# Second cross-attention: x turned by transposing transfers, queries' products behind the turning of the maxima

**Profile.** How to read it: one execution, slowest core, us unless ns; L and a number is a source line. 1 busy time by engine, 2 the same in 40 slices (tenths; PEclk the granted TensorE clock), 3 DMA queues, 4 the chain that set the end, 5 groups by cost and what they waited for, 6 DMA issues and landing times. The chain is left out here.

```text
span 2098.6 us, 34511 instructions
## 1 busy us (share of the span) xinstructions
PE 1635.3 (78%) x11482; PEld 807.2 (38%) x11498; DVE 1292.7 (62%) x3528; ACT 1060.7 (51%) x1463; POOL 979.1 (47%) x987
## 2 busy tenths in 40 slices
PE   4888888888778888267777776467765877899996
PEld 2222222222245456123333333344432444465664
DVE  2667777777158898246666665454527874455555
ACT  2367766666546698135555555245535652233331
POOL 3144545541347740446777776345524872222222
PEclk8589999999879999668888888689986988999999
DMA  5432343330040000333333330222214433677766
GB/s 104 66 58 51 53 64 67 62 51 2 1 129 1 1 1 1 54 52 52 52 52 52 52 52 14 73 47 54 58 23 150 135 132 92 130 139 141 136 127 256
DMA packets 228031, 148.80 MB, mean 71 GB/s; under 512 B 144796, under 2 KB 212508, under 8 KB 227708
## 3 DMA queue, kind: packets, MB, share of 16 engines
q1 hardware_dynamic: 211156, 127.78, 31.1%
q0 software_dynamic: 6480, 18.23, 2.5%
q10 hardware_dynamic: 10224, 0.59, 0.4%
HBM read 69.94 MB, written 47.55 MB: 56 GB/s over the span
## 5 line engine op out<-in xcount | busy, mean ns | idle before, releaser
L653 ACT ACTIVATE at_pexp<-ps 128x1024 f32<-128x1024 f32 (+3 forms) x480 | 385.4, 825 | 198.9 <-PE ps L890 197.8
L714 DVE TENSOR_REDUCE at_mx<-ps 128x1 f32<-128x512 f32 x512 | 324.1, 684 | 139.7 <-PE ps L897 137.7
L897 PE MATMUL ps<-at_ks,at_qs 48*128 48x512 f16 (+3 forms) x1024 | 288.0, 356 | 91.5 <-DVE at_mx L714 42.3
L890 PE MATMUL ps<-at_qs,at_ks 50*128 50x512 f16 (+4 forms) x1024 | 248.6, 340 | 28.8 <-DMA at_qs<-at_mhl 22.8
L950 PE MATMUL ps<-at_pexp,at_vaug 128*32 128x512 f32 (+4 forms) x2048 | 222.6, 528 | 15.1 <-issue 11.5
L161 PE MATMUL ps<-mo_wall,mo_xw 128*128 x852 | 197.5, 382 | 12.5 <-DMA mo_xw<-mo_xs 10.1
L2322 POOL DMA_INDIRECT mo_yd<-mo_xn,mo_idu x71 | 68.1, 959 | 240.1 <-DVE mo_xn L2583 232.7
L716 DVE CUSTOM_DVE_ANT_0 at_junk<-ps,at_lmask 128x192 bf16<-128x192 f32 x384 | 115.3, 352 | 78.7 <-PE ps L897 78.0
L897 PEld LDWEIGHTS ps<-at_ks,at_qs 48*128 48x128 f16 x1024 | 75.2, 97 | 205.5 <-DVE at_mx L714 121.7
L890 PEld LDWEIGHTS ps<-at_qs,at_ks 50*128 50x128 f16 x1024 | 69.9, 97 | 175.0 <-issue 87.9
L161 PEld LDWEIGHTS ps<-mo_wall,mo_xw 128*128 128x128 f16 x852 | 82.9, 98 | 103.1 <-issue 18.9
(11 more groups left out here) (392 smaller groups left out, 3653.4 us busy)
## 6 DMA issues: line engine op xcount, KB each, us to landing
at_qs<-at_scratch SPq DMA_DIRECT2D x96, 128.0 KB, 6.7
at_ks<-at_scratch SPq DMA_DIRECT2D x96, 128.0 KB, 7.3
at_scratch<-at_qkh SPq DMA_DIRECT2D x64, 128.0 KB, 1.8
at_scratch<-at_qkl SPq DMA_DIRECT2D x64, 128.0 KB, 1.8
mo_wall<-mo_yd SPq DMA_DIRECT2D x16, 512.0 KB, 10.9
x_qs<-x_queries SPq DMA_DIRECT2D x48, 128.0 KB
mo_stage<-in_m_gate SPq DMA_DIRECT2D x9, 512.0 KB, 3.5
mo_stage<-in_m_up SPq DMA_DIRECT2D x9, 512.0 KB, 3.6
```

Source lines behind the costliest of these rows:

```text
L653: last = act.activation(columns(pexp[:, U % 2, hh], at, n, stride, width), columns(banks(r, ST[S % 2], 2), at, n, stride, width), ACT.Exp, ...
L714: last = ve.reduce_max(out, score, AX.X)
L890: return nc.tensor.matmul(banks(r, ST[(b * K + k) % 2], 2)[:, piece.at:piece.at + piece.n], ks[rows, b % 2, h // 2, piece.idx * P:(piece.i ...
L897: return nc.tensor.matmul(banks(r, MX[i % 2])[:, piece.at:piece.at + piece.n], qs[rows, (n // 2) % 2, h // 2, piece.idx * P:(piece.idx + 1 ...
```

**Old kernel.**

| what | value |
|---|---|
| time, median of 3 runs | 2093.7 us (2091.93 to 2098.79) |
| the profiled execution's own time | 2100.66 us |
| its span in the profile | 2098.6 us |
| TensorE busy (matmul) | 1635.3 us, 78% |
| VectorE busy | 1292.7 us, 62% |
| ScalarE busy | 1060.7 us, 51% |
| GpSimd busy | 979.1 us, 47% |
| granted clock of TensorE, mean | 0.891 |

**Task.**

```python
# layer 1, 16 heads of 16, L = 512 rows of x, S = 64 rows of context, 8 batches
xn  = layernorm(x)
q   = (xn @ Wq + bq).reshape(B, L, 16, 16).transpose(0, 2, 1, 3)
k, v = (ctx @ Wk + bk), (ctx @ Wv + bv)        # in heads, as q
w   = softmax(einsum('bhld,bhsd->bhls', q, k) * 16 ** -0.5)
out = einsum('bhls,bhsd->bhld', w, v)          # heads joined again
x   = x + out @ Wo + bo
```

**Patch.** The split halves of x are turned by two transposing transfers on SyncE instead of TensorE and ScalarE; `XT` is gone from both. `Q` moves from offsets -6 and -5 to 3 and 3, which on TensorE is behind `MT` (42) of the batch before, one period being 40, and ahead of `OUT` (85) of the batch two before. `QL` moves to 4, `SAVE` to 15, `MHL` from 43 to 42.

```diff
-CROSS1 = {..., "XS": -18, "XT": (-19, -14), "Q": (-6, -5), "QL": -13, "SAVE": -14, "STACK": 15,
-          "MAX": (31, 35, 37, 38), "MS": 31, "MT": 42, "MHL": 43, "ROWS": 55, ...
+CROSS1 = {..., "XS": -18, "TURN": -17, "Q": (3, 3), "QL": 4, "SAVE": 15, "STACK": 15,
+          "MAX": (31, 35, 37, 38), "MS": 31, "MT": 42, "MHL": 42, "ROWS": 55, ...
...
-        xsplit, xhl = sb("xsplit", [P, 2, NJ, D], F16), sb("xhl", [P, 2, 2, NC, T], F16)
+        xsplit, xhl = sb("xsplit", [P, 2, NJ, D], F16), sb("xhl", [P, 2, 2, NJ, NC, P], F16)
...
-        PE_ORDER = ("MAIN", "MAX", "XT", "Q", "MT", "AV", "TO", "YT", "OUT")
-        RINGS = ((("MAX", "MAIN"), (2, 4)), (("XT", "Q", "MT", "YT"), (0, 1)), (("AV", "TO", "OUT"), (6, 7)))
+        PE_ORDER = ("MAIN", "MAX", "Q", "MT", "AV", "TO", "YT", "OUT")
+        RINGS = ((("MAX", "MAIN"), (2, 4)), (("Q", "MT", "YT"), (0, 1)), (("AV", "TO", "OUT"), (6, 7)))
...
+            def turn_x(b):
+                f = b - AHEAD
+                if f >= 2:
+                    sp.wait_ge(q_done, NC * (f - 1))
+                for q in range(2):
+                    sp.wait_ge(xsplit_ready, 2 * f + q + 1)
+                    sp.dma_start_transpose(xhl[:, b % 2, q].rearrange("p j c t -> p (j c) t"), xsplit[:, q].rearrange("p j c -> p (j c)")).then_inc(xh_in, 16)
...
                 for b, _ in due(t, "ROWS"):
                     rows(b)
+                for b, _ in due(t, "TURN"):
+                    turn_x(b)
                 for b, _ in due(t, "SAVE"):
...
-            def turned_x(b, c):
...
-                act.activation(xhl[:, b % 2, :, c, :], banks(r, bank["XT", b, c]).bitcast(F16).rearrange("p (q t) -> p q t", q=2), ACT.Copy).then_inc(xh_ready, 1)
...
-            def transpose_x(b, c):
...
             def queries(b, m):
-                pe.wait_ge(xh_ready, NC * (b - AHEAD + 1))
+                pe.wait_ge(xh_in, 32 * (b - AHEAD + 1))
```

More of the change, by code:

```diff
@@ L1656, in _ @@
                 ffn_step(n)
-CROSS1 = {"STATS": (-31, -29, -28, -28), "RSTD": -18, "APPLY": -22, "XS": -18, "XT": (-19, -14), "Q": (-6, -5), "QL": -13, "SAVE": -14, "STACK": 15,
-          "MAX": (31, 35, 37, 38), "MS": 31, "MT": 42, "MHL": 43, "ROWS": 55, "MAIN": (46, 46, 48, 50), "EXP": (44, 47, 54, 55),
+CROSS1 = {"STATS": (-31, -29, -28, -28), "RSTD": -18, "APPLY": -22, "XS": -18, "TURN": -17, "Q": (3, 3), "QL": 4, "SAVE": 15, "STACK": 15,
+          "MAX": (31, 35, 37, 38), "MS": 31, "MT": 42, "MHL": 42, "ROWS": 55, "MAIN": (46, 46, 48, 50), "EXP": (44, 47, 54, 55),
           "AV": (49, 53, 55, 57), "OT": (54, 56, 58, 58), "TO": (65, 68, 70, 73), "Y": (70, 70, 70, 71), "YS": (62, 66), "YT": (78, 78),
@@ L1685, in cross1_phase @@
             sem(n) for n in ("w_in", "consts", "ctxh_ready", "ctxl_ready", "vps_done", "v_ready", "ones_in", "zeroed"))
-        (xsplit_ready, xt_done, xh_ready, q_done, q_ready, ql_ready, saved, mxs_ready, mx_read, msplit_ready, mt_done, mhl_ready, rows_in) = (
-            sem(n) for n in ("xsplit_ready", "xt_done", "xh_ready", "q_done", "q_ready", "ql_ready", "saved", "mxs_ready", "mx_read", "msplit_ready",
+        (xsplit_ready, xh_in, q_done, q_ready, ql_ready, saved, mxs_ready, mx_read, msplit_ready, mt_done, mhl_ready, rows_in) = (
+            sem(n) for n in ("xsplit_ready", "xh_in", "q_done", "q_ready", "ql_ready", "saved", "mxs_ready", "mx_read", "msplit_ready",
                              "mt_done", "mhl_ready", "rows_in"))
@@ L1698, in stacked_by @@
             return 16 * (6 + 8 * (b // 2))
-        FRONT = ("STATS", "RSTD", "APPLY", "XS", "XT", "Q", "QL", "SAVE")
+        FRONT = ("STATS", "RSTD", "APPLY", "XS", "TURN", "Q", "QL", "SAVE")
         def due(t, kind):
@@ L1705, in due @@
                     if rest == 0 and (AHEAD if kind in FRONT else 0) <= b < nb]
-        PE_ORDER = ("MAIN", "MAX", "XT", "Q", "MT", "AV", "TO", "YT", "OUT")
-        RINGS = ((("MAX", "MAIN"), (2, 4)), (("XT", "Q", "MT", "YT"), (0, 1)), (("AV", "TO", "OUT"), (6, 7)))
-        reader = {"MAX": (mx_read, NJ), "MAIN": (exp_done, 4), "XT": (xh_ready, NC), "Q": (q_ready, NC), "MT": (mhl_ready, 1), "YT": (yh_ready, NC),
+        PE_ORDER = ("MAIN", "MAX", "Q", "MT", "AV", "TO", "YT", "OUT")
+        RINGS = ((("MAX", "MAIN"), (2, 4)), (("Q", "MT", "YT"), (0, 1)), (("AV", "TO", "OUT"), (6, 7)))
+        reader = {"MAX": (mx_read, NJ), "MAIN": (exp_done, 4), "Q": (q_ready, NC), "MT": (mhl_ready, 1), "YT": (yh_ready, NC),
                   "AV": (ot_ready, 4), "TO": (y_ready, NJ), "OUT": (out_read, 2)}
@@ L1792, in split_x @@
                 if f:
-                    pool.wait_ge(xt_done, NC * f)
+                    pool.wait_ge(xh_in, 32 * f)
                 pool.tensor_copy(xsplit[:, 0], norm.xn[:]).then_inc(xsplit_ready, 1)
@@ L1891, in _ @@
                     exps(b, k)
-                for b, c in due(t, "XT"):
-                    turned_x(b, c)
                 for b, m in due(t, "Q"):
@@ L1999, in emptied @@
                     pe.wait_ge(reader[kind][0], reader[kind][1] * f + i + 1)
-            def transpose_x(b, c):
[L2002 to L2008, removed]
             def queries(b, m):
-                pe.wait_ge(xh_ready, NC * (b - AHEAD + 1))
+                pe.wait_ge(xh_in, 32 * (b - AHEAD + 1))
                 emptied(("Q", b, m))
-                product(nc, banks(r, bank["Q", b, m]), [(w, part[:, c, :]) for w, c, part in three("q", m * P, (m + 1) * P, xhl[:, b % 2, 0], xhl[:, b % 2, 1])]).then_inc(q_done, 1)
+                product(nc, banks(r, bank["Q", b, m]), [(w, part[:, :, c, :]) for w, c, part in three("q", m * P, (m + 1) * P, xhl[:, b % 2, 0], xhl[:, b % 2, 1])]).then_inc(q_done, 1)
             def maxima(b, j):
@@ L2078, in _ @@
                     maxima(b, j)
-                for b, c in due(t, "XT"):
-                    transpose_x(b, c)
                 for b, m in due(t, "Q"):
```

**Forecast.** No engine was full; a chain through all of them set a 24.95 us period. Six periods slower by about 2.7 us (16 us), about 5 back in the first, about 4 more in the last: +15 us, 2109 us, range 2092 to 2119.

**Outcome.** Slower: a run takes 1.1% more time than it did.

The changed kernel takes 2122.32 us in the median of 4 runs (2121.01 to 2123.33), the kernel before 2093.58 us (median of 4, 2091.93 to 2098.79). The ratio is 1.0108 with a 95% interval of 1.0077 to 1.0139: slower by 0.8 to 1.4%. The profiled executions differ by 22.0 us in span (2120.6 against 2098.6). The two medians alone are 28.7 us apart, a ratio of 1.0137 inside that interval: the four runs of the kernel before lie low, as 19 later runs of it had a median of 2100.2 us, beside which 2122.32 us is 1.0105.

The account below looks back on a forecast made before the run.

Parts of the forecast that it names:

- The chain: Moved queries ahead of the output product delay GpSimd's bias, low halves, store and stack to 1418.8, 4.2 us past the maxima's start.
- 1.5 us was to come back: Behind the maxima's start, about 1.5 us a period returns, as query products and low halves leave the maxima; an estimate.
- The first and the last interval: First period loses its wait, about 5 us back; the last, which now has queries, pays about 4 us more.
- a period grows by about 2.7 us: Stack 4.2 us late for the maxima, about 1.5 us back behind them; six periods carrying queries give 16 us.
- 6.2 us more: Time the stack's transfers need after the low halves' store lands near 1412.6, ending at 1418.8.
- Two links: Low halves on GpSimd take 2.12 us after the bias, to 1410.1; their store then lands near 1412.6.
- the slack of the stack: In the kernel before, stack bytes moved by 1410.0 and maxima start at about 1414.6: 4.6 us of slack.
- the base: The stage's period in the kernel before, taken as 24.95 us between two turnings of x.
- The other side: Bias and stack stay hidden; each period loses about 1 us, the first another 5: 2083 us. Faster by over 0.3%: 0.14.

**Why the prediction was right in its way and short in its size.**

The main cause of the loss is the order of two operations on GpSimd: the bias of the batch two before stood ahead of the low halves of the queries. With the bias moved behind them, by one number in the table of offsets and nothing else, the changed kernel falls back to 2099.66 us, 1.0003 times the kernel before (0.9986 to 1.0021), and its stage from 199.0 to 176.0 us.

- **The chain.** The forecast was 2109 us, 15 us more than before, and a range of 2092 to 2119 us. Its mechanism was that the moved queries stand ahead of the output product, that the bias waits for that product, the low halves for the bias, the stack for the low halves, and the maxima for the stack. That order held: the bias ended 8.9 us behind the turning of the maxima (9.3 forecast), the low halves 11.0 us (11.4), and TensorE waited for the stack in each of six periods, 5.9 us in the mean. Behind the start of the maxima 1.5 us was to come back, and 1.4 us did (7.6 us to their turning, against 9.0 before).
- **The first and the last interval.** About 5 us were to come back in the first, which loses its wait for the split and its queries: it fell by 5.2 us (31.5 to 26.3). The last was to lose 6.7 us (2.7 and about 4): it lost 5.8 us.
- **The step that failed: "a period grows by about 2.7 us".** The five periods in the middle grew by 4.3 us, 8 us more in all than forecast. With the first and the last interval the stage grew by 22.2 us where 15 was forecast. By the ratio the changed kernel stands at 2116 us (2110 to 2123) beside a kernel before of 2093.6 us, which is inside the range; its own median, 2122.3 us, is above it. The mis-sized term is the stack, "6.2 us more": from its first issue to the maxima it took 8.1 to 8.6 us in these five periods. The 6.2 us were read from the slices in which bytes move; what comes behind the last byte until the waiting engine starts was left out, and that was about 1.5 us where the transposing transfers were held back until the stack had landed. The 0.4 to 0.9 us that remain are not taken apart. Two links that came about 0.4 us shorter each, the low halves and then their store (2.1 us from their end to the issue of the stack, 2.5 forecast), hid part of the error. The same error made the slack of the stack look like 4.6 us; with 8.1 us behind the issue at 1403.78 us of the kernel before, and its next maxima at 1413.45 (1414.6 in the forecast), it was about 1.6 us, an estimate. A smaller part is the base: the period was taken from a pair of turnings of x, 24.95 us apart, where the mean is 24.66 us.
- **The Trainium skill** says, in "DMA: Bandwidth & Descriptors", section "Anatomy of one DMA — SWDGE (gpsimd) path", that a transfer's fixed time of about 2 us is mostly the confirmation that its last byte has landed. That section is on transfers issued by GpSimd; those here are issued by SyncE. The trace has about 1.5 us between the last bytes and the start of the waiting TensorE, which fits it, and does not show what fills that time.
- **The other side.** The forecast's strongest way to a faster kernel was that bias and stack stay hidden, with 2083 us. With the low halves no longer behind the bias the kernel ends level with the one before and not ahead of it: the period is 24.74 us against 24.66 us, and the maxima still wait 1.3 to 2.5 us for the stack. Sparing TensorE and ScalarE the turning of x did not shorten the period, neither there nor with the queries at their old places (24.76 us).
- **The transposing transfers** are not the cause. With the queries at their old places and x still turned by transfers the stage takes 175.2 us, 1.6 us less than before, though the median of that kernel is 0.4% over the kernel before (0.16 to 0.68%), which stays unexplained. With the queries moved and x still turned on TensorE a loss of at least that size is there, 1.0171 (1.0126 to 1.0216), though there TensorE waits 4.5 us a period for the late split of x and not for the stack. With the transfers held back until the stack has landed nothing changes: 1.0107 against 1.0108.

**What to carry to other kernels.**

An operation that is moved on one engine has to be looked for in the program of every engine that takes part in its chain: here the products moved into a free gap of TensorE, and what cost was an addition on GpSimd that the next period did not wait for, standing ahead of an operation that it did wait for. Where an engine issues in program order, such leftovers belong behind; here that gave the 23 us of the stage back. And a transfer's time for a dependency runs from its issue to the start of the engine that waits, not to the last byte.

**What the runs showed of the hardware.**

- A transposing transfer of 128 by 1024 two-byte values from SBUF to SBUF held SyncE for 1.3 us in the median of the changed kernel's twelve and for up to 4.0 us where the stack's six transfers were before it, and landed 3.0 to 6.3 us after its issue. Beside such transfers the stack, 768 KB read from HBM, took 8.35 us from its issue to the maxima in the mean of five, against 7.97 us with the transfers held back. That difference is not clear of the scatter, as the last batch, with no such transfer in either run, took 7.2 and 8.3 us; the stage took 199.0 us either way.
- With the queries moved and x turned on TensorE, one late operation on GpSimd showed up as a wait of TensorE for quite another tile (the split x, 4.5 us a period). The wait named in the trace is the last of the delayed chains to arrive, and not always the one that a theory is about.
